# Product keys: the thresholds of the next chunk narrowed under the score sums

### What is the reference?

```python
def _pk(x, Wq_pk, pk_keys):
    b, n, _ = x.shape
    q = (x @ Wq_pk).reshape(b, n, P, HEADS, DIM_KEY).transpose(2, 0, 1, 3, 4)
    sim = jnp.einsum('pbnhd,pkhd->pbnhk', q, pk_keys)
    scores, idx = jax.lax.top_k(sim, PK_TOPK)
    idx0 = idx[0]
    idx1 = idx[1] * NUM_KEYS
    index = (idx0[..., :, None] + idx1[..., None, :]).reshape(b, n, HEADS, PK_TOPK * PK_TOPK)
    score = (scores[0][..., :, None] + scores[1][..., None, :]).reshape(b, n, HEADS, PK_TOPK * PK_TOPK)
    final_scores, pk_idx = jax.lax.top_k(score, FINAL_TOPK)
    final_indices = jnp.take_along_axis(index, pk_idx, axis=-1)
    final_scores = jax.nn.softmax(final_scores, axis=-1)
    return (final_scores, final_indices)
```

### What was edited?

The threshold stage stays for the first chunk alone. All of x is transposed and stored ahead of it. In the score-sum stage every head also makes the key scores of the next chunk for its own head (slots 20 and 22), narrows them on VectorE during the following head, two instructions in each of the 32 slots, and finishes them (threshold, exp, scale, turn, store) during the one after, in slots 2 to 17. The threshold is added to the scores from a single row, loaded for each head, where it was eight rows and an identity block.

```diff
-            xs = [sb(f"xs{c}", [TP, NT, C]) for c in both]
-            xT = [sb(f"xT{c}", [C, T]) for c in both]
+            xT = sb("xT", [C, M])
+            ident = k["ident"]
+            turned, moved_low, moved_high, stored = (ctx.enter_context(nc.semaphore("pk_" + s)) for s in ("x_turned", "x_moved_low", "x_moved_high", "x_rows_stored"))
+            with nc.Block() as block:
+                @block.sync
+                def _(sp):
+                    sp.wait_ge(moved_low, TILES // 2)
+                    sp.wait_ge(moved_high, TILES // 2)
+                    sp.dma_start(x_rows, xT[:, :]).then_inc(stored, 16)
+                    sp.wait_ge(stored, 16)
+
+                @block.tensor
+                def _(pe):
+                    for n in range(TILES // 2):
+                        if n >= 4:
+                            pe.wait_ge(moved_low, n - 3)
+                            pe.wait_ge(moved_high, n - 3)
+                        pe.transpose(ps[1][:, n % 4, 0:TP], xn[:, 2 * n:2 * n + 2, :].rearrange("p t c -> p (t c)"), ident[0:TP, 0:TP]).then_inc(turned, 1)
...
-            tick = sb("tick", [1, LANES * 16])
-            ident = k["ident"]
-            phases = ["x", "turn", "xT", "xT_store:16", "sim", "sim_out", "m0", "r0", "m1", "r1", "m2", "cand",
+            phases = ["sim", "sim_out", "m0", "r0", "m1", "r1", "m2", "cand",
                       "b0", "c0", "b1", "c1", "b2", "mid", "clamp", "diff", "exp", "z", "zinv", "pack", "t_turn", "t_out", "t_store:64"]
             ch = Chain([ctx.enter_context(nc.semaphore(f"pk_step{c}")) for c in both], phases)
...
-                    with pe.Fori(0, PAIRS) as i:
-                        for c in both:
-                            pe.wait_ge(step[c], done(i, "x"))
-                            pe.transpose(ps[c][:, 0, 0:TP], xs[c][:, :, :].rearrange("p t c -> p (t c)"),
-                                         ident[0:TP, 0:TP]).then_inc(step[c], 1)
-                        for c in both:
-                            pe.wait_ge(step[c], done(i, "xT_store"))
-                            for t in range(NT):
-                                for q in range(2):
-                                    ins = pe.matmul(ps[c][0:TP, 2 * t + q, :], xT[c][:, t * TP:(t + 1) * TP],
-                                                    sw[:, 4 * q:4 * q + 4, :].rearrange("p n k -> p (n k)"), start=True, stop=True)
-                            ins.then_inc(step[c], 1)
-                        for c in both:
-                            pe.wait_ge(step[c], done(i, "pack"))
-                            pe.matmul(ps[c][0:2 * R, 0, 0:TP], tg[c][:, :], ident[0:TP, 0:TP], start=True, stop=True).then_inc(step[c], 1)
+                    for c in both:
+                        pe.wait_ge(step[c], ch.before(0))
+                        for t in range(NT):
+                            for q in range(2):
+                                ins = pe.matmul(ps[c][0:TP, 2 * t + q, :], xT[:, c * T + t * TP:c * T + (t + 1) * TP],
+                                                sw[:, 4 * q:4 * q + 4, :].rearrange("p n k -> p (n k)"), start=True, stop=True)
+                        ins.then_inc(step[c], 1)
+                    for c in both:
+                        pe.wait_ge(step[c], done(0, "pack"))
...
+            xb, xa, gb, xc = sb("xb", [KD, CHUNK]), sb("xa", [C, CHUNK]), sb("gb", [128, CHUNK]), sb("xc", [C, CHUNK])
+            sim = [sb(f"sim{q}", [TP, 2 * TT, NK]) for q in range(2)]
+            srt, cand, best = sb("srt", [TP, TT, NP, SORT]), sb("cand", [TP, TT, NCAND]), sb("best", [TP, TT, SORT])
+            eg, low, th, z = sb("eg", [TP, TT, TOP + 1]), sb("low", [TP, TT]), sb("th", [TP, TT]), sb("z", [TP, TT])
+            tg, tgT, tick = sb("tg", [TP, 2 * TT]), sb("tgT", [2 * TT, TP]), sb("tick", [1, 16])
...
+            ROUNDS = ["m0", "r0", "m1", "r1", "m2", "cand", "b0", "c0", "b1", "c1", "b2"]
+            sc = Chain([sem("next_scores")], ["sim", "sim_out"])
+            nw = Chain([sem("narrowing")], ROUNDS)
+            fi = Chain([sem("threshold")], ["mid", "clamp", "diff", "exp", "z", "zinv", "pack", "t_turn", "t_out", "t_store:32"])
+            SC, NW_, FI = sc.sem[0], nw.sem[0], fi.sem[0]
+            SIM_AT, SIM_OUT_AT, TURN_AT, T_OUT_AT, EXP_AT = 20, 22, 15, 17, 6
+            LAST_AT = {2: "mid", 3: "clamp", 4: "diff", 11: "z", 12: "zinv", 13: "pack"}
+            ROOM = [2] * KT
+            PLACES = [(name, n) for name in ROUNDS for n in range({"m": 2 * TT, "r": 2 * TT}.get(name[0], TT))]
+            assert sum(ROOM) == len(PLACES), (sum(ROOM), len(PLACES))
+
+            def stages(first, last, hd):
+                return not last, not (first and hd == 0) and not (last and hd > 0), not (first and hd < 2) and not (last and hd > 1)
...
+                            fresh, _, ending = stages(first, last, hd)
+                            if more:
+                                sp.wait_ge(prs, pre.after(g, "rows"))
+                                sp.sem_inc(row_free, 1)
+                                if hd == NH - 1:
+                                    sp.wait_ge(FI, fi.after(g - (NH - 1), "t_store"))
+                                    sp.sem_inc(row_free, 1)
+                                    sp.dma_start(xb[C:KD, :], t_rows[0, 0:1, CHUNK:M][:, bass.ds(ck * CHUNK, CHUNK)]).then_inc(row_loaded, 16)
+                                else:
+                                    if not first:
+                                        sp.wait_ge(FI, fi.after(g - (NH - 1), "t_store"))
+                                    sp.sem_inc(row_free, 1)
+                                    sp.dma_start(xb[C:KD, :], t_rows[0, hd + 1:hd + 2, bass.ds(ck * CHUNK, CHUNK)]).then_inc(row_loaded, 16)
+                            if hd == 0 and not first and not last:
+                                sp.wait_ge(SC, sc.after(g - 1, "sim"))
+                                sp.sem_inc(xc_free, 1)
+                                sp.dma_start(xc[:, :], x_rows[:, CHUNK:M][:, bass.ds(ck * CHUNK, CHUNK)]).then_inc(xc_loaded, 16)
...
+                            if ending:
+                                sp.wait_ge(FI, fi.after(g - 2, "t_out"))
+                                sp.sem_inc(thresholds_turned, 1)
+                                for w_ in range(2):
+                                    rows_ = t_rows[w_, (hd - 2) % NH:(hd - 2) % NH + 1, :]
+                                    rows_ = rows_[:, CHUNK:M][:, bass.ds(ck * CHUNK, CHUNK)] if hd >= 2 else rows_[:, bass.ds(ck * CHUNK, CHUNK)]
+                                    sp.dma_start(rows_.rearrange("a (t p) -> (a t) p", p=TP), tgT[w_ * TT:(w_ + 1) * TT, :]).then_inc(FI, 16)
...
+                        pe.wait_ge(row_loaded, g * 16 + 16)
                         pe.matmul(X[:, 0:CHUNK], keys[:, hd, :], xb[:, :], start=True, stop=True).then_inc(prs, 1)
+
+                    def next_scores(g, hd, ck, bank, free):
+                        pe.wait_ge(SC, sc.before(g))
+                        if hd == 0:
+                            pe.wait_ge(xc_loaded, ck * 16 + 16)
+                        if free:
+                            for c in both:
+                                pe.wait_ge(step[c], done(g - 1, "kv"))
+                        for b in range(TT):
+                            ins = pe.matmul(out[0:TP, bank, b * 2 * NK:(b + 1) * 2 * NK], xc[:, b * TP:(b + 1) * TP], sw[:, hd, :], start=True, stop=True)
+                        ins.then_inc(SC, 1)
+
+                    def turn_thresholds(j, bank):
+                        for c in both:
+                            pe.wait_ge(step[c], done(j + 1, "kv"))
+                        pe.wait_ge(FI, fi.after(j, "pack"))
+                        pe.matmul(out[0:2 * TT, bank, 0:TP], tg[:, :], ident[0:TP, 0:TP], start=True, stop=True).then_inc(FI, 1)
...
+                                        if not (first and hd == 0) and not (last and hd > 0):
+                                            pe.wait_ge(SC, sc.after(g - 1, "sim_out"))
+                                        if last and hd in (1, 2):
+                                            pe.wait_ge(FI, fi.after(g - 3, "t_out"))
...
+                                if ending and t == TURN_AT:
+                                    turn_thresholds(g - 2, 1 - hd % 2)
+                                if fresh and t == SIM_AT:
+                                    if ending:
+                                        pe.wait_ge(FI, fi.after(g - 2, "t_out"))
+                                    next_scores(g, hd, ck, 1 - hd % 2, not alone)
...
+                                if ending and t == EXP_AT:
+                                    a.wait_ge(FI, fi.after(g - 2, "diff"))
+                                    a.activation(eg[:, :, :], eg[:, :, :], ACT.Exp).then_inc(FI, 1)
+                                if ending and t == T_OUT_AT:
+                                    a.wait_ge(FI, fi.after(g - 2, "t_turn"))
```

(210 more changed lines are left out.)

13 lines of the change are left out of this document (2 added, 11 removed).

### Where does the old version spend its time?

One profiled execution on the slowest core, in us unless ns is written; L12 is line 12 of the kernel. 1 busy time (PEld: TensorE's weight loads), 2 busy tenths in 40 slices (PEclk: granted clock), 3 DMA queues, 4 the chain that ended last, 5 costly groups with the idle time before them and its releaser, 6 DMA issues. The chain is left out here.

```text
span 15742.1 us, 165820 instructions
## 1 busy us (share of the span) xinstructions
PE 9507.7 (60%) x40873; PEld 6113.2 (39%) x40873; DVE 8561.1 (54%) x28578; ACT 5409.5 (34%) x12611; POOL 2385.8 (15%) x2261
## 2 busy tenths in 40 slices
PE   2397799967911116999999999999891001010000
PEld 1286577745800003444444444444691000000000
DVE  5555566656778886666666666666666711110112
ACT  1263466633500003555555555555450000000000
POOL 0000000000000000000000000000000167777774
PEclk6697899978955558999999999999995555555555
DMA  0000000000000003344344434434001052222222
GB/s 4 4 1 2 4 1 1 1 3 2 1 3 2 2 2 79 98 99 99 95 98 99 98 98 98 99 94 98 22 1 21 6 47 26 21 23 20 21 19 40
DMA packets 453902, 611.45 MB, mean 39 GB/s; under 512 B 167594, under 2 KB 422147, under 8 KB 432926
## 3 DMA queue, kind: packets, MB, share of 16 engines
q1 hardware_dynamic: 378338, 562.36, 14.9%
q0 software_dynamic: 74592, 38.28, 4.2%
HBM read 366.17 MB, written 43.76 MB: 26 GB/s over the span
## 5 line engine op out<-in xcount | busy, mean ns | idle before, releaser
L1699 PE MATMUL pm_out<-pm_w,pm_tab 128*128 128x484 f32 x8192 | 4011.1, 570 | 8.9 <-DVE pm_w L1864 7.2
L1864 DVE SCALAR_TENSOR_TENSOR pm_w<-pm_sums,pm_e 128x484 f32<-128x484 f32 x4096 | 2646.4, 658 | 1038.1 <-ACT pm_e L1792 955.7
L1792 ACT ACTIVATE pm_e<-pm_sums 128x484 f32<-128x484 f32 x4096 | 2316.3, 574 | 1415.6 <-PE pm_sums L1713 1412.9
L2523 POOL DMA_INDIRECT g_got<-gat_sources,ed_idx x2048 | 2138.8, 1044 | 711.4 <-issue 694.7
L1699 PEld LDWEIGHTS pm_out<-pm_w,pm_tab 128*128 128x128 f32 x8192 | 1554.5, 191 | 1055.0 <-DVE pm_w L1864 601.4
L1713 PE MATMUL pm_sums<-pm_mv,pm_pick 96*128 96x484 bf16 x4096 | 1512.9, 370 | 34.0 <-DMA pm_mv<-pm_parts 20.1
L2531 PE MATMUL g_ps<-k_ident,g_xs 121*128 121x121 f32 x32 | 14.6, 461 | 2504.6 <-DMA gat_expert_rows<-g_y 1421.3
L2650 DVE TENSOR_TENSOR g_y<-g_ps,g_b 121x512 f32<-121x512 f32 x32 | 22.1, 692 | 1944.7 <-DMA gat_expert_rows<-g_y 1375.9
L113 POOL TENSOR_TENSOR xn<-h,s_st 121x1024 f32<-121x1024 f32 x1 | 2.9, 2938 | 6795.7 <-DVE s_st L94 6795.7
L2531 PEld LDWEIGHTS g_ps<-k_ident,g_xs 121*128 121x128 f32 x32 | 5.8, 182 | 2511.9 <-DMA gat_expert_rows<-g_y 1427.4
L1456 PE MATMUL pk_ps<-k_ident,pk_tg 121*32 121x121 f32 x64 | 16.2, 408 | 1280.6 <-DVE pk_tg L1546 1280.6
(11 more groups left out here) (537 smaller groups left out, 18650.6 us busy)
## 6 DMA issues: line engine op xcount, KB each, us to landing
pm_tab<-in_L_ffn_tables SPq DMA_DIRECT2D x128, 2048.0 KB, 8.3
pm_mv<-pm_parts SPq DMA_DIRECT2D x3072, 60.5 KB, 2.4
g_got<-gat_sources,ed_idx POOLq DMA_INDIRECT x2048
pm_gb<-pk_threshold_rows SPq DMA_DIRECT2D x128, 242.0 KB, 7.9
gat_running<-g_rec SPq DMA_DIRECT2D x16, 1536.0 KB
gat_expert_rows<-g_y SPq DMA_DIRECT2D x32, 242.0 KB
g_y<-gat_expert_rows SPq DMA_DIRECT2D x4, 1936.0 KB
gat_heads<-ed_same SPq DMA_DIRECT2D x4, 1024.0 KB
```

The lines of the kernel that those rows point to most:

```text
L1699: pe.matmul(out[:, hd % 2, 0:CHUNK], tab[hd % 2][:, t, :], w[:, t % NW, :], start=(t == 0), stop=(t == KT - 1)).then_inc(used, 1)
L1792: a.activation(e[:, t % NW, :], sums[:, t % NB, 0:CHUNK], ACT.Exp).then_inc(exp_ready, 1)
L1864: v.scalar_tensor_tensor(out=w[:, t % NW, :], in0=sums[:, t % NB, 0:CHUNK], scalar=0.0, in1=e[:, t % NW, :], op0=ALU.is_gt, op1=ALU.mult). ...
L2523: g.indirect_dma_start(got[c][:, w, :], None, rows, bass.IndirectOffsetOnAxis(ap=idx[:, i * W + w:i * W + w + 1].bitcast(U32), axis=0)).th ...
```

### How fast was the old version?

| | before |
|---|---|
| median of 3 runs | 15747.46 us (15746.02 to 15751.23) |
| the profiled execution | 15743.96 us, its span 15742.1 us |
| busy in the whole span | PE 9507.7, PEld 6113.2, DVE 8561.1, ACT 5409.5, POOL 2385.8 us |
| MAX8 on the key scores (threshold stage), first and last start | 4385.6 and 5961.7 us |

### What happened to the run time?

The edit saved 8.0% of the run time.

The changed kernel takes 14492.77 us (median, 14487.57 to 14494.98), against 15746.67 us before on the same chip: a ratio of 0.9203, 95% interval 0.9193 to 0.9213. The profiled execution has a span of 14489.6 us, 1252.5 us less than the 15742.1 us before.

| part of the program | before | after | difference |
|---|---|---|---|
| start of the program to the first score-sum matmul | 6038.0 us | 4529.3 us | -1508.7 us |
| first score-sum matmul to the last attention turn of the stage | 5114.2 us | 5367.5 us | +253.3 us |
| the rest | 4589.9 us | 4592.8 us | +2.9 us |

A forecast was written before the change was run, and what follows sets the result against it. VectorE was taken to bound the old threshold stage and TensorE the score-sum stage. From 15744 us, 1485 saved ahead and 340 given back (120 heads at 2.8 us) made 14600 us, range 14440 to 14800.

The forecast's parts named there:

- The saving ahead of the sums: Before the score-sum stage: 15 of 16 threshold iterations removed, 1509 us, less about 25 us of added preparation; about 1485 us saved.
- The floor of TensorE: Score-sum stage: four score matmuls and one turn a head, two passes each at about 185 ns, add 1.8 us, giving 41.6.
- VectorE nearly full, most of it hidden: Score-sum stage: narrowing at 13 us a head brings VectorE from 25.1 to 38 us; slack hides most, 1 us stalls charged.
- The forecast that placement would matter: Score-sum stage: where mask, residue or MATCH_REPLACE pairs meet, VectorE needs longer than TensorE; three slots of slack hide most.
- case without stalls: Score-sum stage: with no VectorE stalls charged on the heads, the kernel's time would be 14460 us.
- the case of 80 us a head: Score-sum stage: clock falls to 0.50, a head takes about 80 us, kernel near 19,200 us; chance of slower 0.02.
- The rival: Score-sum stage: VectorE stalls break TensorE's density, clock falls from 1.00 to 0.50, near 19,200 us; chance of slower 0.02.

### Why was the prediction right?

**The main cause.** The kernel is 1254 us faster because VectorE's top-k narrowing, which ran alone for 15 iterations while TensorE was nearly idle, now runs in the idle time that VectorE had in the score-sum stage. There, for each chunk of 484 tokens, a head is a loop of 32 slots, in each of which TensorE makes 128 sums and adds earlier weights times the table; 120 heads carry the new work. The threshold stage took 1629 us before and takes 120 us after; the score-sum stage went from 5114.2 to 5367.5 us, so 253 us are given back. VectorE's 1153 us of added busy time is almost free: with 53 of each head's 64 narrowing instructions left out, 904 us of that, the kernel got only 56 us faster. What is given back is mostly TensorE's own new matmuls, since TensorE was busy in 726.41 of 730 us already: the slot with the four matmuls of the next chunk's key scores grew by 1.16 us and the slot with the turn of the finished thresholds by 0.40 us, together 187 us in 120 heads.

**The saving ahead of the sums**, forecast as about 1485 us, was 1508.7 us. Fifteen iterations are 15 x 101.6 = 1525 us by the spacing of the token copies (4372.5 us the first of all, 5897.1 us the first of the last iteration). The new preparation takes 19.2 us from the first transpose at 4373.41 us to the first score matmul at 4392.65 us, where the old loop needed 3.6 us (4372.79 to 4376.43 us). The 25 us allowed for it was too much, and the iteration was taken 1 us short.

**The floor of TensorE**, forecast as 1.8 us more a head, had the right mechanism. With the 53 narrowing instructions left out, the stage was still 200.8 us longer than before, 1.67 us a head. The group of four score matmuls stretches its slot from 1.02 us to 2.18 us, the turn from 1.02 to 1.42 us: 1.56 us together. The price of one score matmul was wrong: it was taken as two weight loads of 185 ns, and three of four left out in 112 heads saved 72.6 us of the stage, 0.216 us each. That is the time of the columns; two loads would be 0.37 us, so the loads were mostly hidden. Timeline of TensorE, changed kernel:
```profile
5720.33 0.37 PE L1780 MATMUL pm_sums<-pm_mv,pm_pick 96*128 96x484 bf16 x1
5720.54 0.98 PE L1765 MATMUL pm_out<-pm_w,pm_tab 128*128 128x484 f32 x2
5721.44 1.13 PE L1754 MATMUL pm_out<-pk_sw,pm_xc 64*121 64x128 f32 x8
5722.51 0.38 PE L1780 MATMUL pm_sums<-pm_mv,pm_pick 96*128 96x484 bf16 x1
```
A float32 matmul of 484 columns takes 0.81 us between starts, 1.67 ns a column; 128 columns at that rate are 0.214 us, which is the measured price. The rest of the group's 1.16 us, 0.30 us, lies at its two ends: with one score matmul instead of four its slot is still 0.50 us longer, 0.28 us over the columns. The turn, with 121 columns, costs 0.20 us over its columns. Such a group differs from its neighbours in shape, and no run shows which part of that costs the time. The Trainium skill, page "FP8 and Floating Point Precision", section "TensorE Precision Notes", says that true FP32 takes four passes through the array; with the clock at 2.4 GHz (granted clock 1.00) an estimate from that page's four passes is 4 x 128 / 2.4 = 213 ns. The measured 216 ns agree.

**VectorE nearly full, most of it hidden**, held as a mechanism and was over-sized twice. The narrowing was taken as 13 us a head and measured 9.6 us. The stalls were taken as 1 us a head; 2.11 us of growth less TensorE's 1.56 leaves 0.55 us, of which 0.44 us went with the 53 narrowing instructions (a stage 52.5 us shorter). This is the term that was mis-sized most. Most of it falls in two of the 32 slots, 0.23 and 0.24 us, next to VectorE's work on the residue of the next head's scores, as the forecast had said of such slots. VectorE's share of the stage is 81% (4365.9 of 5367.5 us), not the 38 of 41.6 us, 91%, that the forecast implied. Its instructions kept overlapping between the weight instructions, as this timeline of VectorE in the changed kernel shows:
```profile
5740.87 0.64 DVE L2009 SCALAR_TENSOR_TENSOR pm_w<-pm_sums,pm_e 128x484 f32<-128x484 f32 x1
5741.43 0.15 DVE L1981 SCALAR_TENSOR_TENSOR pm_th<-pm_th,pm_low 121x4 f32<-121x4 f32 x1
5741.50 0.34 DVE L1955 MAX8 pm_srt<-pm_sim 121x8 f32<-121x64 f32 x2
5741.77 0.64 DVE L2009 SCALAR_TENSOR_TENSOR pm_w<-pm_sums,pm_e 128x484 f32<-128x484 f32 x1
```
An instruction of 0.64 us is followed after 0.56 us, and two MAX8 of 215 ns cost 0.27 us together. The 53 instructions left out cost 903.9 us over 120 heads, 142 ns each. The Trainium skill, page "VectorE: DVE Perf Modes", section "The DRAIN you can't avoid", says that the next operation does not start until the pipeline is empty, but that one which is not held starts earlier; the starts above are of the second kind, and none of them was held.

**The forecast that placement would matter** (three slots of slack cover a slot where VectorE needs longer than TensorE) was right: the same instructions, four in each of slots 0 to 15 and none in the rest, cost 170 us, 1.43 us a head. TensorE's listed waits for the weights went from 10.5 to 111.0 us in all, and the turn waited 49.4 us for the thresholds, where no wait was listed for it. Short stalls are not in these sums (last section), so the waits fall short of the 170 us.

**The sum.** Forecast 14600 us in a range of 14440 to 14800, measured 14492.8 us. The 107 us between them are three sizes: 24 us more saved ahead, (1.8 - 1.56) x 120 = 29 us less of TensorE, (1.0 - 0.55) x 120 = 54 us fewer stalls. All three erred to the same side, so nothing cancelled. The forecast's case without stalls, 14460 us, was nearer than its likeliest one; by its own terms (15744 - 1485 + 1.8 x 120) it is 14475 us, and the case of 80 us a head is 19,080 rather than 19,200 us. Neither slip touches the forecast.

**The rival**, that broken density would drop TensorE's clock from 1.00 to 0.50, did not occur. The granted clock was 1.00 (2.4 GHz) in this stage in every run, also with the crowded placement, where TensorE was busy for 5359.8 of 5539.3 us (96.8%).

**What stays open.** With both parts thinned (53 narrowing instructions and three of four score matmuls out), 134.7 us of the 253.3 remain. By the length of the slots, 48 us are the turn (0.40 us a head) and 65 us what is left of the score matmuls (0.50 us in 112 heads, 1.16 in 8). The last 20 or so fall in slots 3 to 5, above all in the first head of a chunk; their cause was not tested. Nor was the turn taken out by itself.

### What carries over to other kernels?

When a stage is bound by VectorE and a later one by TensorE, the first one's work for the next round can go under the second, in small portions over all slots; here 7.5 of the 9.6 us of VectorE work in a loop of 40 us cost 0.44 us. The bill comes from the full engine: count what the moved work puts on TensorE, by float32 columns (1.67 ns each here), plus 0.2 to 0.3 us for each group of another shape. Before trusting a sum of busy times, compare the need of both engines slot by slot against the depth of the buffers, since the same work crowded into half of the slots cost 170 us. Look for the few slots that pay, by the spacing of starts: here two of 32 carried the price of the narrowing. Whether an uneven placement that spares them would do better was not tried.

### What did the runs show of the hardware that was not expected?

TensorE's drawn busy time hides short stalls. Leaving 53 of each head's 64 narrowing instructions out took no instruction from TensorE, and its busy time in the stage still fell from 5324.0 to 5278.3 us: of the 52.5 us that the stage became shorter, 45.7 us had been shown as busy. The timeline of the changed kernel shows how:
```profile
5708.01 0.37 PE L1780 MATMUL pm_sums<-pm_mv,pm_pick 96*128 96x484 bf16 x1
5708.21 0.98 PE L1765 MATMUL pm_out<-pm_w,pm_tab 128*128 128x484 f32 x2
5709.03 0.37 PE L1780 MATMUL pm_sums<-pm_mv,pm_pick 96*128 96x484 bf16 x1
5709.50 1.08 PE L1765 MATMUL pm_out<-pm_w,pm_tab 128*128 128x484 f32 x2
5710.42 0.37 PE L1780 MATMUL pm_sums<-pm_mv,pm_pick 96*128 96x484 bf16 x1
```
The first slot takes 1.02 us, the second 1.39 us, and no idle time stands beside either. The pair that adds the weights starts 0.47 us behind the sums instead of 0.20, 0.27 us late. Of that, 0.17 us lie under the drawn end of the sums' matmul (5709.40 us), and 0.10 us are a gap too short to be listed; the other 0.10 us of the slot are in the stalled pair, drawn 1.08 us long instead of 0.98. In the changed kernel this slot takes 1.39 us in every head of chunks 3 to 14, where it takes 1.14 us with the narrowing left out, and yet the listed waits of TensorE for weights are 14 in the whole stage. The spacing of starts tells what the busy share (99.2%) does not, and so does the row of the weight load, which has the wait (0.78 us, for VectorE's weights).
